# Masks' table and both masks made on the chip by VectorE and GpSimd in place of a loaded table

**Trace summary.** One profiled execution on the slowest core, in us unless ns is written; L12 is line 12 of the kernel. 1 busy time (PEld: TensorE's weight loads), 2 busy tenths in 40 slices (PEclk: granted clock), 3 DMA queues, 4 the chain that ended last, 5 costly groups with the idle time before them and its releaser, 6 DMA issues.

```text
span 123.7 us, 2236 instructions; the slowest of 8 cores (122.0 to 123.7 us)
## 1 busy us (share of the span) xinstructions
PE 117.8 (95%) x752; PEld 100.8 (81%) x752; DVE 96.9 (78%) x237; ACT 65.4 (53%) x192; POOL 65.9 (53%) x71
## 2 busy tenths in 40 slices
PE   6999999897999999999999999999999999999990
PEld 6994456685688888889988999999999999999860
DVE  1779686899989776999898879999999999431032
ACT  4010475999677796878924555465456454311000
POOL 3304572788999915997692440355448696400000
PEclk9999999999999999999999999999999999999998
DMA  3899568299996099999970000554454500000004
GB/s 68 146 284 352 204 199 200 73 334 236 335 327 212 16 270 307 291 310 306 281 293 29 0 0 5 170 169 172 167 172 172 166 7 0 5 0 0 0 1 168
DMA packets 6295, 19.94 MB, mean 161 GB/s; under 512 B 747, under 2 KB 1515, under 8 KB 5867
## 3 DMA queue, kind: packets, MB, share of 16 engines
q1 hardware_dynamic: 4972, 15.79, 40.8%
q0 software_dynamic: 1024, 3.80, 10.7%
q10 hardware_dynamic: 288, 0.22, 1.1%
HBM read 19.28 MB, written 0.52 MB: 160 GB/s over the span
## 4 chain that ended last, share of the span: by engine, by line
PE 87%; POOL 5%; DVE 3%; issue 1%; ACT 1%; DVEq 0%; POOLq 0%
PE bank L1002 48%; PE bank L1147 8%; PE bank L1029 6%; PE bank L1129 5%; PE bank L1019 5%; PE bank L1117 5%; PE bank L1011 4%; POOL rstd L372 2%; PE bank L1038 2%; PE bank L1213 2%; POOL km L379 1%; POOL rope_S L406 1%; ACT sq L503 1%; PE bank L1070 1%; PE bank L1153 1%
## 5 line engine op out<-in xcount | busy, mean ns | idle before, releaser
L457 POOL TENSOR_TENSOR low<-full,high 128x512 fp32r<-128x512 f32 x16 | 22.2, 1393 | 21.3 <-ACT high L588 21.3
L588 ACT ACTIVATE high<-full 128x512 fp32r<-128x512 f32 x21 | 12.9, 629 | 11.1 <-DVE full L934 11.0
L1002 PE MATMUL bank<-x1H,high 128*128 128x256 f32 x64 | 18.2, 285 | 0.0
L1002 PE MATMUL bank<-x1H,low 128*128 128x256 f32 x64 | 18.0, 281 | 0.0
L1002 PE MATMUL bank<-x1L,high 128*128 128x256 f32 x64 | 17.9, 280 | 0.0
L934 DVE SCALAR_TENSOR_TENSOR full<-int,s_up 128x512 f32<-128x512 int32 x16 | 17.2, 1077 | 0.0
L1002 PE MATMUL bank<-high,x2H 128*128 128x512 f32 x32 | 12.6, 395 | 0.0
L1002 PE MATMUL bank<-high,x2L 128*128 128x512 f32 x32 | 12.6, 395 | 0.0
L1002 PE MATMUL bank<-low,x2H 128*128 128x512 f32 x32 | 12.6, 394 | 0.0
L1002 PEld LDWEIGHTS bank<-x1H,high 128*128 128x128 f32 x64 | 12.1, 189 | 0.6
L1002 PEld LDWEIGHTS bank<-x1H,low 128*128 128x128 f32 x64 | 12.1, 189 | 0.6
(11 more groups left out here) (178 smaller groups left out, 300.3 us busy)
## 6 DMA issues: line engine op xcount, KB each, us to landing
int<-w_steps SPq DMA_DIRECT2D x16, 512.0 KB, 10.1
wkv_raw<-wkv SPq DMA_DIRECT2D x2, 512.0 KB, 10.3
s_up<-s_up_in SPq DMA_DIRECT2D x1, 1024.0 KB, 8.1
upB<-up_b POOLq DMA_DIRECT2D x1, 1024.0 KB, 7.9
wo_raw<-wo SPq DMA_DIRECT2D x1, 1024.0 KB, 8.3
dnA<-dn_a POOLq DMA_DIRECT2D x1, 768.0 KB, 9.7
xT_raw<-xT SPq DMA_DIRECT2D x2, 256.0 KB, 6.8
wq_raw<-wq SPq DMA_DIRECT2D x2, 256.0 KB, 7.0
```

The costliest lines, as they stand in the source:

```text
L457: nc.gpsimd.tensor_tensor(low_w, full_w, high_w.bitcast(F32), ALU.subtract).then_inc(low_up, 1)
L588: nc.scalar.activation(half_of(slots[j % SLOTS][HIGH], half), full_of(j, half), ACT.Copy).then_inc(high, 1)
L1002: mm = nc.tensor.matmul(dst, w, m, start=(first and i == 0), stop=(last and i == len(pairs) - 1))
```

**Starting point.**

| what | us |
|---|---|
| median of 3 runs | 125.74 |
| lowest and highest of the runs | 125.17, 125.75 |
| profiled execution, its own time | 125.56 |
| span of the profiled core (slowest) | 123.7 |
| spans of the 8 cores | 122.0 to 123.7 |
| TensorE busy (matmul) | 117.8 (95%) |
| VectorE busy | 96.9 (78%) |
| ScalarE busy | 65.4 (53%) |
| GpSimd busy | 65.9 (53%) |

**Task.**

```python
q = _rope(_rms(x @ Wq.T), pos)               # pos = kv_lens[:, None] + arange(T)
k = _rope(_rms(x @ Wk.T), pos); v = x @ Wv.T
k_blocks = k_blocks.at[blk, :, off, :].set(k) # rows written into the pages
v_blocks = v_blocks.at[blk, :, off, :].set(v)
scores = einsum('bghtd,bgsd->bghts', qg, k_all) * SCALE
allowed = (kpos <= pos) & (kpos > pos - WINDOW)      # WINDOW = 256
scores = where(allowed, scores, -inf)
o = softmax(scores) @ v_all @ Wo.T
y1 = o @ w_up + b_up + o @ w_up_lora_a @ w_up_lora_b
y2 = relu(y1) @ w_down + b_down + relu(y1) @ w_down_lora_a @ w_down_lora_b
return x + y2
```

**Patch.** The table is no longer an input and its DMA is gone. At its start GpSimd writes two tables of integers into `steep`: `band` with column minus partition, and `before` with the column; it turns the second into the ramp. VectorE turns `band` into 0 or -BIG with three operations ahead of the integer inputs. Behind the second batch of row numbers, where it comes to the key weights, VectorE adds the start position to the ramp, cuts it at zero and makes both masks. ScalarE's `positions_before` and GpSimd's two `mask_of` are gone.

```diff
@@ -205,7 +205,7 @@
         mid.close()
         att.close()
 
-        ints_in, own_in, cst_in, masks_dma, ffn_dma, scales_in = [sem(n) for n in ("ints_in", "own_in", "cst_in", "masks_dma", "ffn_dma", "scales_in")]
+        ints_in, own_in, cst_in, ffn_dma, scales_in = [sem(n) for n in ("ints_in", "own_in", "cst_in", "ffn_dma", "scales_in")]
         xo_in, lora_in, wo_in, old_in = [sem(n) for n in ("xo_in", "lora_in", "wo_in", "old_in")]
         x_in, wq_in = [sem(f"x_in{i}") for i in range(2)], [sem(f"wq_in{i}") for i in range(3)]
         wkv_in = [sem(f"wkv_in{i}") for i in range(2)]
@@ -223,7 +223,8 @@
             sem(n) for n in ("row_out", "k_sums", "k_rstd", "km1_ready", "km2_ready", "kr_ready", "kn_ready", "rows_ready", "values_ready")]
         ms2_ready = sem("ms2_ready")
         qT_ready, qh, ql, kT_ready, kh, kl = [sem(n) for n in ("qT_ready", "qh", "ql", "kT_ready", "kh", "kl")]
-        kv_neg_ready, before_ready, mask_ready = sem("kv_neg_ready"), sem("before_ready"), sem("mask_ready")
+        kv_neg_ready, steep_ready, before_ready, mask_ready = [
+            sem(n) for n in ("kv_neg_ready", "steep_ready", "before_ready", "mask_ready")]
         sc_ready, sc_free, scales_turned, exp_ready, pT_ready, pt_act, pt_dve, pv_ready = [
             sem(n) for n in ("sc_ready", "sc_free", "scales_turned", "exp_ready", "pT_ready", "pt_act", "pt_dve", "pv_ready")]
         rden_ready, on_ready, oT_ready, o_out = [sem(n) for n in ("rden_ready", "on_ready", "oT_ready", "o_out")]
@@ -249,6 +250,8 @@
         last_rows, low_rows, bias_rows = slice(2 * LR, 4 * LR), slice(4 * LR, 6 * LR), slice(6 * LR, P)
         low_and_bias = slice(low_rows.start, bias_rows.start + 1)
 
+        band, before = steep[:, 0:KQ * P], steep[:, KQ * P:]
+
         def full_of(j, half):
 
             return full_bank[j % 2][:] if half == 1 and j >= PREP else half_of(slots[j % SLOTS][FULL], half)
@@ -306,7 +309,6 @@
             for t in range(KT):
                 sp.wait_ge(xg_in[t], 16)
             sp.wait_ge(old_in, 16 * TT)
-            sp.dma_start(steep[:], masks_in).then_inc(masks_dma, 16)
             sp.dma_start(ffn[:], ffn_in).then_inc(ffn_dma, 16)
             sp.dma_start(upB_raw[low_and_bias, :], up_b[low_and_bias, :]).then_inc(lora_in, 16)
             sp.dma_start(dnB_raw[low_rows, :], dn_b[low_rows, :]).then_inc(lora_in, 16)
@@ -340,6 +342,10 @@
             nc.gpsimd.iota(slots_i[:], pattern=[[1, NBLK]], base=0, channel_multiplier=0).then_inc(numbered, 1)
             nc.gpsimd.memset(neg_half[:], -0.5).then_inc(consts, 1)
             nc.gpsimd.memset(half_pi[:], float(np.pi / 2)).then_inc(consts, 1)
+            nc.gpsimd.iota(band.bitcast(I32), pattern=[[1, KQ * P]], base=0, channel_multiplier=-1).then_inc(numbered, 1)
+            nc.gpsimd.iota(before.bitcast(I32), pattern=[[1, KT * P]], base=0, channel_multiplier=0).then_inc(numbered, 1)
+            pool.wait_ge(numbered, 5)
+            nc.gpsimd.tensor_scalar(before, before.bitcast(I32), -STEEP, STEEP * T, ALU.mult, ALU.add).then_inc(steep_ready, 1)
             pool.wait_ge(ints_in, 16)
             nc.gpsimd.tensor_scalar(kv_neg[:], iin[:, C_KVO:C_KVO + 1], -STEEP, 1.0, ALU.mult, ALU.mult).then_inc(kv_neg_ready, 1)
 
@@ -359,12 +365,6 @@
             pool.wait_ge(old_idx, 1)
             for t in range(TT):
                 gather(old[:, t, :], kv_rows, old_i[:, t:t + 1]).then_inc(old_in, 16)
-
-            def mask_of(t):
-                pool.wait_ge(before_ready, 1)
-                at = KQ * P + t * P
-                nc.gpsimd.tensor_tensor(mask[t][:], steep[:, 0:KQ * P], steep[:, at:at + KQ * P], ALU.subtract).then_inc(mask_ready, 1)
-
 
             def factor(row, n, step, done):
                 nc.gpsimd.tensor_scalar(ms2[:, row, 0:n], ms[:, row, 0:n], 1.0 / HD, EPS, ALU.mult, ALU.add).then_inc(ms2_ready, 1)
@@ -412,7 +412,6 @@
             key_sines(1)
             key_factor(1, 3)
             key_factor(2, 4)
-            mask_of(0)
             query_product(qm1, "C", 1, qm1_pool)
             query_product(qm2, "S", 1, qm2_ready)
             key_sines(KT - 1)
@@ -423,7 +422,6 @@
             a, b, o = [v.rearrange("p (h e d) -> p h e d", h=H, e=2) for v in (qm1[1][:], qm2[1][:], qrot[:])]
             nc.gpsimd.tensor_tensor(o[:, :, 0, :], a[:, :, 0, :], b[:, :, 1, :], ALU.subtract).then_inc(qr_pool, 1)
             nc.gpsimd.tensor_tensor(o[:, :, 1, :], a[:, :, 1, :], b[:, :, 0, :], ALU.add).then_inc(qr_pool, 1)
-            mask_of(1)
             for dst, src, done in ((upB, up_b, upB_high), (upA, up_a, upA_high), (dnA, dn_a, dnA_high), (dnB, dn_b, dnB_high)):
                 nc.gpsimd.dma_start(dst[:], src).then_inc(done, 16)
             query_factor(1, 6)
@@ -527,11 +525,6 @@
                 nc.scalar.activation(qs[0][:, :, t * P:t * P + P], qT_bank[t][:].rearrange("p (c t) -> p c t", c=KD), ACT.Copy).then_inc(qh, 1)
 
 
-            def positions_before():
-                act.wait_ge(masks_dma, 16)
-                act.wait_ge(kv_neg_ready, 1)
-                nc.scalar.activation(steep[:, KQ * P:], steep[:, KQ * P:], ACT.Relu, bias=kv_neg[:]).then_inc(before_ready, 1)
-
             token_high(0)
             kv_weights_high(KD - 1)
             queries_out(0)
@@ -557,7 +550,6 @@
 
             raw_rows(2)
             key_sums(2)
-            positions_before()
             query_high(0)
             queries_out(1)
             for t in range(KQ):
@@ -649,6 +641,10 @@
 
             dve.wait_ge(numbered, 2)
             nc.vector.tensor_scalar(squares[:], apart[:], 0, None, ALU.is_equal).then_inc(ident_ready, 1)
+            dve.wait_ge(numbered, 4)
+            after(nc.vector.tensor_scalar(sm[0][:], band.bitcast(I32), 0, None, ALU.is_gt))
+            after(nc.vector.scalar_tensor_tensor(out=sm[1][:], in0=band.bitcast(I32), scalar=float(T), in1=sm[0][:], op0=ALU.is_le, op1=ALU.mult))
+            banded = then(nc.vector.tensor_scalar(band, sm[1][:], -1.0, BIG, ALU.add, ALU.mult))
             dve.wait_ge(ints_in, 16)
             page = then(nc.vector.tensor_scalar(page_i[:], iin[:, C_KVR:C_KVR + 1], 4, None, ALU.arith_shift_right))
             then(nc.vector.tensor_tensor(base_f[:], iin[:, C_BASE:C_BASE + 1], iin[:, C_KVR:C_KVR + 1], ALU.subtract))
@@ -749,6 +745,13 @@
             then(nc.vector.tensor_scalar(gt_i[:], id_i[:], T - 1, None, ALU.bitwise_and))
             until(batch)
             batch = then(nc.vector.tensor_copy(gb_f[:], gb_i[:]))
+            dve.wait_ge(steep_ready, 1)
+            dve.wait_ge(kv_neg_ready, 1)
+            nc.vector.tensor_scalar(before, before, kv_neg[:, 0:1], 0.0, ALU.add, ALU.max).then_inc(before_ready, 1)
+            until(banded)
+            dve.wait_ge(before_ready, 1)
+            for t in range(TT):
+                nc.vector.tensor_tensor(mask[t][:], band, before[:, t * P:t * P + KQ * P], ALU.subtract).then_inc(mask_ready, 1)
             dve.wait_ge(cst_in, 16)
             weights_low(0)
             until(batch)
@@ -1272,10 +1275,7 @@
     sign = ((lane >= 6 * LR) & (lane < 6 * LR + 2)).astype(np.float32)[:, None]
     inv = [np.float32(1.0) / np.float32(THETA) ** np.float32(i / HALF) for i in range(HALF)]
     csts = [every(inv), every(range(B)), sign]
-    j = np.arange(KQ * P)
-    band = np.where((j <= lane[:, None] + T) & (j > lane[:, None]), 0.0, -BIG).astype(np.float32)
-    steep = every(-STEEP * (np.arange(KT * P) - T))
-    return ints, csts, np.concatenate([band, steep], 1)
+    return ints, csts
 
 
 def kernel(**inputs):
@@ -1299,7 +1299,7 @@
     def everywhere(v):
         return np.repeat(v.reshape(1, -1), P, 0)
 
-    int_consts, f_consts, masks = constants()
+    int_consts, f_consts = constants()
     x, table, kv = get("x"), get("itok_Bx257_0_4111"), get("itok_B_37_3939")
     Wq, Wk, Wv = [get(f"L0_cond_W{n}") for n in "qkv"]
```

More of the change, by code:

```diff
@@ L88, in two_pi_parts, with build @@
     return parts + [float(np.float32(rest))]
-def build(nc, ints, own_pages, csts, masks_in, xT, x_rows, x_own, wq, wkv, wo, kv_rows, w_steps, s_up_in, s_dn_in, ffn_in, up_a, dn_a, up_b, dn_b, out):
+def build(nc, ints, own_pages, csts, xT, x_rows, x_own, wq, wkv, wo, kv_rows, w_steps, s_up_in, s_dn_in, ffn_in, up_a, dn_a, up_b, dn_b, out):
     keep = ExitStack()
@@ L1319 @@
         "csts": np.concatenate(f_consts + [everywhere(get(f"L0_cond_{n}_norm_scale")) for n in "qk"], 1),
-        "masks_in": masks,
         "x_rows": x.reshape(B * T, D),
@@ L1343 @@
     nc = _bacc.Bacc("TRN2", target_bir_lowering=False, num_devices=1)
-    order = ["ints", "own_pages", "csts", "masks_in", "xT", "x_rows", "x_own", "wq", "wkv", "wo", "kv_rows", "w_steps", "s_up_in", "s_dn_in", "ffn_in", "up_a", "dn_a", "up_b", "dn_b"]
+    order = ["ints", "own_pages", "csts", "xT", "x_rows", "x_own", "wq", "wkv", "wo", "kv_rows", "w_steps", "s_up_in", "s_dn_in", "ffn_in", "up_a", "dn_a", "up_b", "dn_b"]
```

**After the run.** Slower: a run takes 0.64% more time than it did.

The changed kernel is slower by 0.64%: the ratio to the kernel before is 1.0064, with a 95% interval of 1.0036 to 1.0093. The medians are 126.18 us (20 runs) against 125.52 us (20 runs) for the kernel before in the same comparison. The ratio leaves out the slow runs, those in which one die was over 1% longer at a lower clock or the time over 1.5% above the fastest, so it is not the quotient of these medians. The forecast was no difference; the kernel became slower by 0.66 us of median.

The account below looks back on a forecast made before the run. The prediction took a TensorE chain to bound the kernel almost throughout. Start 0, key weights up to 0.1 us lost and removed work 0 to 0.1 us gained made net about 0: 125.7 us, range 125.1 to 126.4 us.

Parts of the forecast that it names:

- the change acts only before 41 us: Whole span: almost throughout a TensorE chain; only before 41 us do short waits for VectorE, ScalarE and GpSimd lie on it.
- 0 to 0.1 us of gain: Work removed from ScalarE and GpSimd, and the load: gain 0 to 0.1 us, as GpSimd's later products aren't waited for.
- the forecast's sum: Start 0, key weights up to 0.1 us of loss, removed work 0 to 0.1 us of gain: net about 0.
- the band's three operations end near 3.7 us: Start: three VectorE operations, about 0.4 to 0.5 us each, from near 2.3 us, fit before the inputs at 3.87; cost 0.
- The prediction's strongest way to be wrong: Start: VectorE and GpSimd slow each other, overrun both waits and pass 0.8 us to the end: 126.5 us; slower 0.18.
- The 1.4 us of positions and masks: Key weights: VectorE's added work, 0.4 us over its 1.03 us idle; the next 0.37 us idle leaves up to 0.1.
- ScalarE's 0.71 us: ScalarE work removed; its gain disappears in a 0.99 us wait shortly afterwards for a key transpose that hangs on VectorE.
- the 448 KB less of load: Load removed with the table; counted among the removed work, whose whole gain was put at 0 to 0.1 us.

**Why the prediction was wrong.**

**Main cause.** Work was taken off GpSimd, so its later operations moved ahead and fell on VectorE's. The change freed GpSimd of 2.8 us of mask work (1.83 and 1.00 us). So on the slowest core it issued its loads of low-rank weights at 38.5 instead of 41.0 us. Before, GpSimd had waited 1.35 us for the first of them to land; now it did not wait, and began the weights' low parts (each one subtraction) at 47.8 instead of 49.0 us. The longest of them, 1.83 us on dnA (low-rank weights of the feed-forward layer), then ran when VectorE came to its third dequantisation, the turning of 128x512 stored integers of a feed-forward weight into float32. That took 1.33 us instead of 0.99, and it began 0.13 us late, as the first dequantisation had been held up longer in the same way (1.46 instead of 1.30 us). The scores behind it came 0.47 us late, and TensorE waited for ScalarE's exponential: the third transposed attention output stood at 60.11 instead of 59.64 us, and all of the slowest core's 0.5 us arose there. With one wait that holds the operation on dnA back behind the third dequantisation, and nothing else undone, that dequantisation took 0.67 or 0.68 us on all eight cores and the ratio fell from 1.0064 (1.0036 to 1.0093) to 1.0002 (0.9970 to 1.0034). The kernel before, with only these loads issued at the earlier place, was slower by 0.52% (0.19% to 0.84%).

**The step that failed.** The prediction said that the change acts only before 41 us, and priced the work taken from GpSimd at 0 to 0.1 us of gain, because nobody waits for its products there. The measured loss shows that the first is wrong: the last operation that the diff touches ended at 41.0 us, and the loss arose between 54.7 and 60.1 us. The reason for the gain is beside the point: an engine that waits for nothing of GpSimd's can still be stopped by it. What was missing was a term for when GpSimd's later operations would run; on the slowest core it measured 0.5 us. The trace of the kernel before already held it. On four of its eight cores the stretch from the first score to the third transposed attention output took 25.66 us or more, on three 25.13 to 25.15 us and on one 25.34; the slowest core was one of the quick ones. The quick cores are those on which that load landed late: GpSimd had waited 0.85 to 2.01 us for it on these three cores and the one between, and at most 0.47 us on the four with 25.66 us or more. The prediction read only the slowest core. The changed kernel had 25.6 us or more on seven cores. The median of 126.18 us lies within the forecast range of 125.1 to 126.4 us, but by luck: nothing in the forecast's sum leads there.

**The block itself.** In the changed kernel's trace the third dequantisation starts at 55.50 us, GpSimd's operation ends at 56.28 us and the dequantisation at 56.83 us. That is 0.78 us until GpSimd is done and 0.55 more. The first one starts at 49.53 us, a GpSimd operation on upB (also low-rank weights) ends at 50.44 us, and the dequantisation takes 1.46 us: 0.91 and again 0.55. With GpSimd held off the third takes 0.67 or 0.68. The dequantisation reads two operands from SBUF, the integers and the scales. VectorE's score operation reads one of its operands from a PSUM bank and keeps to 0.60 to 0.62 us on all cores, with GpSimd running too. The Trainium skill says under "Who interferes with whom" of SBUF — State Buffer that a VectorE instruction with two SBUF inputs contends with a GpSimd instruction that reads SBUF, that the shared ports are an exclusive lock, and that an instruction with at most one SBUF input, outside VectorE's 2-port modes, does not contend. The 0.78 us until GpSimd's end and the unchanged 0.60 to 0.62 us agree with it.

**The start.** The prediction let the band's three operations end near 3.7 us, ahead of the inputs. They ended at 4.16 us. GpSimd's iota and multiplication ran beside the first two (0.69 and 0.87 us; 0.36 us for the third, with GpSimd idle), but these two also read integers, and what of their length is the overlap is not shown. So no core's VectorE began on the inputs before 4.08 us, where the mean had been 3.79; the row numbers came 0.15 us later and the first score 0.04 us later. The prediction's strongest way to be wrong was that both engines slow each other at the start and pass on 0.8 us. That was the right kind of mechanism at the wrong place. Leaving the three operations out moved the ratio from 1.0064 to 1.0046 (two separate comparisons) and, with the long GpSimd operation held back, from 1.0002 to 0.9987, each time less than the intervals, and the mean spans of two pairs on a common chip gave -0.07 and +0.15 us. The term is small, and whether it is over zero stays open.

**The key weights.** The 1.4 us of positions and masks measured 1.5 us, and the first low part of the key weights moved from 14.05 to 14.90 us on average. On four of the eight cores this left VectorE no idle time before the tokens' low part. It cost nothing that shows in the whole: with the masks there, but without the band's operations and with the long operation held back, the ratio was 0.9987 (0.9955 to 1.0018).

**ScalarE and the load.** The prediction gave nothing for ScalarE's 0.71 us, because it would wait for a key transpose, and this held: ScalarE waited 1.00 us for the same transpose as before (0.99). That the 448 KB less of load gave nothing was not tested by itself.

**What stays open.** The slowest core of one profiled execution lost 0.5 us, the medians 0.66 us, and the ratio amounts to 0.8 us. How often cores of the kernel before have the quick pattern, over many executions, was not counted; only profiled ones show it. Holding back only the operation on dnA takes the third dequantisation below the 0.99 us that it had before, so the ratio of 1.0002 may hold a small cost of the change elsewhere.

**What to carry to other kernels.**

When work is taken off an engine that nobody waits for, follow that engine forward to its next long operations and ask which engine they will then meet. Here a GpSimd operation on SBUF held VectorE's dequantisation, which has two SBUF inputs, until it ended. Read all cores of a trace for the stretch in question: a kernel whose cores already fall into two patterns can be pushed into the longer one by a change far away. One wait that orders the long GpSimd operation behind the VectorE operation it would stop can be enough; here it brought the ratio from 1.0064 back to 1.0002.

**What the runs showed of the hardware.**

The wait goes both ways and is settled by who starts first. In the changed kernel with the masks put back on GpSimd, on core 2, VectorE's first dequantisation started at 48.42 us, just ahead of GpSimd's second operation on upB at 48.43: the dequantisation took 0.68 us, and this GpSimd operation 1.81 us where the first took 1.27. The four on upB took 6.21 us together instead of the 5.67 us of the changed kernel's core 3. The first pair of lines is that kernel, core 2; the second is the changed kernel, core 3.

```profile
48.42 0.68 DVE L940 SCALAR_TENSOR_TENSOR full<-int,s_up 128x512 f32<-128x512 int32 x1
```

```profile
47.08 6.21 POOL L444 TENSOR_TENSOR upB<-upB_raw,upB 33x512 fp32r<-33x512 f32 x4 [0.54 <-POOL rstd L376]
```

```profile
49.53 1.46 DVE L937 SCALAR_TENSOR_TENSOR full<-int,s_up 128x512 f32<-128x512 int32 x1
```

```profile
47.82 5.67 POOL L438 TENSOR_TENSOR upB<-upB_raw,upB 33x512 fp32r<-33x512 f32 x4 [0.17 <-POOL rstd L372]
```

In the changed kernel GpSimd's second of the four operations had started at 49.16 us, 0.37 us ahead of VectorE. So 0.01 us ahead or 0.37 us behind made a difference of 0.78 us for VectorE.
